# Attention over 128 sequences: values' product in one burst at the slot's end, then the transposition of the shift

**Trace summary.** One profiled execution on the slowest core, in us unless ns is written; L12 is line 12 of the kernel. 1 busy time (PEld: TensorE's weight loads), 2 busy tenths in 40 slices (PEclk: granted clock), 3 DMA queues, 4 the chain that ended last, 5 costly groups with the idle time before them and its releaser, 6 DMA issues.

```text
span 980.1 us, 34940 instructions
## 1 busy us (share of the span) xinstructions
PE 909.8 (93%) x12162; PEld 754.1 (77%) x12162; DVE 716.8 (73%) x1901; ACT 677.2 (69%) x1157; POOL 577.3 (59%) x500
## 2 busy tenths in 40 slices
PE   2679999999999999999999999999999999999852
PEld 1468878888888888888888888888888888887742
DVE  3356767787778888787877787878778787877842
ACT  2237757777777777777777777777777777776742
POOL 5555556656666666666656666666656666663111
PEclk9799999999999999999999999999999999999975
DMA  6776868888888788898878888898888888977452
GB/s 137 171 197 183 236 170 232 218 245 242 236 222 227 223 224 237 223 250 226 238 215 226 216 236 228 243 239 227 231 222 228 221 238 225 255 206 193 117 122 73
DMA packets 149601, 208.31 MB, mean 213 GB/s; under 512 B 33775, under 2 KB 67630, under 8 KB 149551
## 3 DMA queue, kind: packets, MB, share of 16 engines
q1 hardware_dynamic: 149550, 207.64, 79.8%
HBM read 68.19 MB, written 17.83 MB: 88 GB/s over the span
## 4 chain that ended last, share of the span: by engine, by line
PE 78%; DMA 8%; SPq 6%; issue 3%; DVE 2%; POOL 1%; ACT 1%; POOLq 0%; ACTq 0%; DVEq 0%
PE qk_bank L453 19%; PE pv_bank L516 11%; PE st_bank L502 11%; PE s_bank L488 10%; PE misc_bank L549 8%; PE v_bank L467 8%; DMA stack_q<-shift 4%; SPq L359 4%; PE s_bank L491 3%; PE st_bank L505 3%; PE misc_bank L546 2%; PE misc_bank L525 2%; DMA den<-o_raw 2%; PE v_bank L464 1%; DMA recip_all<-recip_dram 1%
## 5 line engine op out<-in xcount | busy, mean ns | idle before, releaser
L646 ACT ACTIVATE probs<-st_bank,key_bias 128x512 f32<-128x512 f32 x512 | 324.0, 684 | 212.4 <-PE st_bank L505 208.5
L733 DVE TENSOR_REDUCE row_shift<-s_bank 128x4 f32<-128x512 f32 x512 | 338.2, 682 | 128.7 <-PE s_bank L491 125.5
L502 PE MATMUL st_bank<-stack_q,stack_k 128*128 128x128 bf16 x2048 | 176.6, 221 | 7.8 <-DMA stack_q<-shift 7.3
L488 PE MATMUL s_bank<-stack_k,stack_q 126*128 126x128 bf16 x2048 | 175.7, 219 | 4.9 <-DMA stack_k<-k_part 4.6
L516 PE MATMUL pv_bank<-probs,v_aug 128*32 128x128 f32 x4096 | 167.7, 279 | 5.6 <-ACT o_raw L660 4.7
L502 PEld LDWEIGHTS st_bank<-stack_q,stack_k 128*128 128x128 bf16 x2048 | 128.8, 98 | 50.5 <-issue 32.6
L488 PEld LDWEIGHTS s_bank<-stack_k,stack_q 126*128 126x128 bf16 x2048 | 142.8, 97 | 6.5 <-issue 5.5
L944 POOL TENSOR_TENSOR o_all<-o_all,recip_all 128x256 f32<-128x256 f32 x128 | 95.2, 747 | 73.3 <-DMA recip_all<-recip_dram 73.3
L927 POOL TENSOR_TENSOR rest<-proj,k_part 128x512 f32<-128x512 f32 x64 | 74.5, 1164 | 87.3 <-DVE k_part L721 87.3
L935 POOL TENSOR_TENSOR q_part<-rest,q_part 128x512 bf16<-128x512 f32 x64 | 74.2, 1159 | 81.1 <-DVE q_part L726 81.1
L491 PE MATMUL s_bank<-tail_qk,id_bf 128*128 128x152 bf16 x512 | 118.7, 232 | 0.0
(11 more groups left out here) (93 smaller groups left out, 1981.4 us busy)
## 6 DMA issues: line engine op xcount, KB each, us to landing
stack_q<-q_part SPq DMA_DIRECT2D x192, 256.0 KB, 4.7
stack_k<-k_part SPq DMA_DIRECT2D x192, 256.0 KB, 4.4
xT_raw<-xT SPq DMA_DIRECT2D x32, 512.0 KB, 4.3
cT_raw<-cT SPq DMA_DIRECT2D x32, 512.0 KB, 4.1
x_rows<-x SPq DMA_DIRECT2D x32, 512.0 KB, 3.7
o_all<-o_raw SPq DMA_DIRECT2D x128, 128.0 KB, 4.2
recip_all<-recip_dram SPq DMA_DIRECT2D x128, 128.0 KB, 2.6
out<-z SPq DMA_DIRECT2D x32, 512.0 KB, 3.3
```

What stands on the lines that cost most here:

```text
L488: pe.matmul(s_bank[c % 2][:, (h % CH) * P:(h % CH + 1) * P], stack_q[g % 2][0:SHIFT_ROW, h, tok(b)], stack_k[g % 2][0:SHIFT_ROW, h, tok(b) ...
L502: pe.matmul(st_bank[c % 2][:, (h % CH) * P:(h % CH + 1) * P], stack_k[g % 2][:, h, tok(b)], stack_q[g % 2][:, h, tok(b)], start=(h % CH == ...
L646: act.activation(probs[:, c, :], st_bank[c % 2][:], ACT.Exp, bias=key_bias[:, b % RING:b % RING + 1], scale=D ** -0.5).then_inc(exp_done, 1)
L733: dve.tensor_reduce(row_top[:, b % 2, CH * c:CH * c + CH], s_bank[c % 2][:].rearrange("p (h k) -> p h k", k=P), AX.X, ALU.max).then_inc(ma ...
```

**Old kernel.**

| what | value |
|---|---|
| median of 3 runs | 979.42 us (979.0 to 980.96) |
| profiled execution, time / span | 981.83 us / 980.1 us |
| PE busy (matmul) | 909.8 us, 93% |
| PEld busy (weight load) | 754.1 us, 77% |
| DVE (VectorE) busy | 716.8 us, 73% |
| ACT (ScalarE) busy | 677.2 us, 69% |
| POOL (GpSimd) busy | 577.3 us, 59% |
| mean granted TensorE clock | 0.97 |
| share of PE in the chain that ended last | 78% |

**Task.**

```python
Q = relu(x @ Wq + bq); K = relu(ctx @ Wk + bk); V = relu(ctx @ Wv + bv)    # float32
scores = Q_h @ K_h.T / 4                     # each of 16 heads
scores = where(key_masks == 0 or above_diagonal, -2**32 + 1, scores)
out = concat_h(softmax(scores) @ V_h)
out = x + relu(out @ Wo + bo)
out = (out - mean) / (std(ddof=1) + 1e-8)    # over the 256 features
```

**Change tried.** All four chunks of `weighted_v` are issued together at the end of the slot of their own sequence, after both projections; `transpose_shift` follows them, one slot earlier by number than before (for the sequence whose maxima VectorE takes in this very slot), and waits for the sum that reads the output projection (`z_done`). VectorE copies the shift as the first thing of a slot, and SyncE issues the shift's DMA first in its slot. On TensorE:

```diff
             def transpose_shift(s):
 
-                b = s.n - LB - 1
+                b = s.n - LB
                 wait(pe, parts_done, s.seqs(b + 1))
+                if s.has(s.n - LW, NB):
+                    wait(pe, z_done, s.seqs(s.n - LW + 1))
+                elif s.n % G == 1 and s.has((s.n - 5) // G, NG):
+                    wait(pe, key_bias_done, s.at(2 * ((s.n - 5) // G + 1), 4))
...
             def key_sums(s, g):
 
                 wait(pe, part1_done, s.seqs(G * (g + 1)))
+                if s.has(s.n - LB - 1, NB):
+                    wait(pe, shift_done, s.seqs(s.n - LB))
...
             def project_out(s):
...
                     wait(pe, shift_done, s.seqs(s.n - LB))
+                elif s.has(b - 1, NB):
+                    wait(pe, z_done, s.seqs(b))
...
                     if pair == 0:
-                        if s.has(n - 1 - LW, NB):
-                            wait(pe, z_done, s.seqs(n - LW))
                         if r == 1 and s.has((n - 5) // G, NG):
                             key_sums(s, (n - 5) // G)
-                        if s.has(n - LB - 1, NB):
-                            transpose_shift(s)
-                        if s.has(n - LC - 1, NB):
-                            for c in (2, 3):
-                                weighted_v(s, n - LC - 1, c)
                         if s.has(n, NB):
                             project_qk(s)
                     else:
-                        if s.has(n - LC, NB):
-                            for c in (0, 1):
-                                weighted_v(s, n - LC, c)
                         if s.has(n - LW, NB):
                             project_out(s)
                         if s.has(n - LV, NB):
                             project_v(s)
+                        if s.has(n - LC, NB):
+                            for c in range(NC):
+                                weighted_v(s, n - LC, c)
+                        if s.has(n - LB, NB):
+                            transpose_shift(s)
```

On VectorE, and on SyncE in the same sense (the block that sends `shift` to `stack_q` goes from behind `xT_raw`'s load to the head of the slot):

```diff
                 scored, shifted = s.has(n - LB, NB), s.has(n - LB - 1, NB)
+                if shifted:
+                    shift_rows(s)
                 if s.has(n - 1, NB):
                     first_part(s)
                 if scored:
                     row_max(s, 0)
-                if shifted:
-                    shift_rows(s)
-                if scored:
                     row_max(s, 1)
```

More of the change, by code:

```diff
@@ L362, in slot @@
                 n, r = s.n, s.n % G
+                b = n - LB - 1
+                if s.has(b, NB):
+                    wait(sp, shift_done, s.seqs(b + 1), True)
+                    sp.dma_start(stack_q[b // G % 2][SHIFT_ROW:P, :, tok(b)],
+                                 shift[:, b % 2, :]).then_inc(shift_in[b % 2], 16)
                 g = (n - 14) // G
@@ L372, in slot @@
                     sp.dma_start(xT_raw[:], xT_v[:, :, bass.ds(t0, GT)]).then_inc(xT_in, 16)
[L373 to L377, removed]
                 if r == 2 and s.has(g, NG):
```

**After the run.** The kernel now needs 1.0% less time.

The changed kernel took 971.2 us (median of 20 runs, 965.71 to 981.39), the kernel before on the same occasions 981.87 us (979.0 to 986.21). The ratio is 0.9895, 95% interval 0.9872 to 0.9919: about 1% faster, a third of the forecast, and 971 us lies above the range. The profiled execution took 973.09 us.

What follows compares the result with a forecast made beforehand. The prediction took TensorE to set the pace, the other engines waiting for it. Saving 0.24 us for each of 128 sequences, 31 us, from 979 us, it forecast 949 us, range 938 to 966.

Steps and rivals of the forecast that it cites:

- The saving on TensorE: TensorE, values' product: one burst for two drops one entry and exit, 0.29 us per sequence; 0.24 taken, times 128, 31 us.
- a possible small loss: TensorE, end of the joined burst: the transposition comes by itself, a reason to take 0.24 us of the 0.29.
- The new waits: TensorE's transposition, waiting for the shift's parts and its own slot's residual sum: looked covered, nearly 2 us of work between.
- waits elsewhere: Outside PE's wait for the shift's DMA: might eat the gain on its 7.3 us; no size given.
- The shift's DMA starts earlier, so most of the 7.3 us goes: PE's wait for the shift's DMA: issued earlier in the slot, so most of 7.3 us should go.
- The strongest way to the other side: Slot's end: VectorE's chain outlasts the burst, TensorE waits 0.5 us per slot, 1,012 us; slower by over 0.2% given 0.11.

**Why the prediction was wrong.**

**The main cause.** The change did shorten TensorE's slot (one sequence enters in each, and four make a group), by 0.29 us where nothing waits, but its new order of issues on SyncE held back a 512 KB load, which then ran together with a second one right ahead of the fills of the stacked operands (Q and K of a group, 1.5 MB each), and the late DMAs took most of the gain back. With SyncE's order of before and everything else as changed the kernel took 953.2 us, with both loads of the group's first slot ahead of the shift's DMA 946.9 us, against 971.2 us as changed and 981.9 us before.

**The saving on TensorE: right, and a little larger.** The forecast read 0.09 us for going into a 32-column product and 0.20 us for coming out, 0.29 us for one pair fewer per slot, took 0.24 us of it, and 31 us in all. An undisturbed slot went from 6.88 to 6.59 us, that is the whole 0.29; in the 96 slots of the loop (24 groups in the middle of the run) 27.2 us were won. What the forecast didn't see is that this needs the transposition of the shift as well. It is 32 columns wide and stood next to a burst; with the burst joined alone and the transposition left where it was, the kernel took 981.8 us against 982.9, because the lone transposition cost 0.25 us itself. It was taken for a possible small loss, and without it next to nothing was won.

**The new waits: the step that failed.** The forecast checked the waits that the change writes down, the transposition's for the shift's parts and for the residual sum, and found them covered. That was right: TensorE waited under 2 us for them in the whole run. It did not follow the issues that the diff moves on SyncE, so its sum, 979 less 31 us, had no term for waits that grow; it said only that waits elsewhere may eat the small gain on the shift's DMA. SyncE issues in order, so with the shift's DMA at the head of the slot the 512 KB load behind it waits for VectorE's copy and for the issue of the shift's DMA itself: in the group shown it went out 1.7 us into the first slot instead of 0.1. The DMA engines were 0.24 busy in the first 3 us (before: 0.97), and then two loads and two fills ran in one stretch of 18 us at full load. The waiting in the loop grew from 2 to 19 us.

**"The shift's DMA starts earlier, so most of the 7.3 us goes": wrong.** The 7.3 us are what TensorE waited for this DMA before; now it waited 16.5 us for it. In the second slot of a group VectorE had copied the shift by 508.30, but SyncE was still issuing the fill, sent it at 509.77, and it had the fill's bytes ahead of it. The Trainium skill says in DMA: Bandwidth & Descriptors, Queues, rings and completion order, that each DMA engine takes the descriptors of a ring in order. The trace agrees: issued at 509.77 behind the 1.5 MB of the fill, these 8 KB had none of their 256-byte packets started before 513.12, 3.3 us later, and released TensorE at 514.78, 5.0 us later; in the first slot, with next to nothing ahead, the packets started 1.4 us after the issue (502.00 and 503.36).

**The strongest way to the other side.** What could make the kernel slower, the forecast said, is VectorE's chain of maxima, shift and sum, ending after the burst so that TensorE stands still at each slot's end (1,012 us). VectorE did run late in the third slot, but by the denominators' DMA in front of it, for which it waited 45.1 us (before: 6.0). This was an effect among others and no cause by itself: with the reciprocals taken from the group before, so that VectorE didn't wait, the kernel took 981.7 us; with TensorE's wait for the shift taken away, 975.2; with both, 983.5, all the stall now at the fill of `stack_k`. Each time the stall moved to the next reader of a late DMA.

**What stays open.** Why the kernel was about 0.8% slower with VectorE's wait taken away than with it, and 1.2% slower with both waits taken away, isn't shown; with both taken away the granted clock of the ten runs was 0.951 to 0.965 against 0.965 to 0.972 in the kernel before beside them. In the run with SyncE's order put back, the reciprocals' store in the third slot also went ahead of the shift's DMA; it wasn't separated from the load of the first slot. In the loop of the changed kernel TensorE waited for nothing that comes of that store, so the load is the likelier of the two. The step from 953.2 to 946.9 us is that of one load alone.

**What to carry to other kernels.**

Price a diff on every queue it touches: moving one small DMA to the head of an in-order issuer holds back all that stands behind it until its data are ready, and a large load that slips by 1.6 us into the way of a critical fill can take back much of what the compute change brings (here the order of issues alone was worth 18 us, 971.2 against 953.2). When taking one wait away only makes the next one longer, look for the common supplier, here the DMA queue, rather than at the waiters. On TensorE, keep all products of one column width together, small transpositions too: here a single lone one paid 0.25 us, nearly the whole 0.29 us of a way in and a way out.

**What the runs showed of the hardware.**

One 32-column transposition between 128-column matmuls cost TensorE 0.25 us, while a burst of the values' product, the same transposition behind it and the way out took 1.05 us together. And the same bytes in another order took less time: in the loop of 96 slots the DMA engines moved 233.8 GB/s in the changed kernel and 240.7 GB/s with both loads first, at nearly the same bytes (153.5 and 153.6 MB), in 656.5 and 638.3 us. A DMA share of 0.90 in the changed kernel's loop was no sign of a full system.
